# Four row groups at a time for the mixing products of row 0, row 1's transposes in other banks, and a new order of work in an RWKV-6 layer gated by a binarized FFN

**Trace summary.** How to read it: one execution, slowest core, us unless ns; L and a number is a source line. 1 busy time by engine, 2 the same in 40 slices (tenths; PEclk the granted TensorE clock), 3 DMA queues, 4 the chain that set the end, 5 groups by cost and what they waited for, 6 DMA issues and landing times.

```text
span 131.7 us, 3023 instructions; the slowest of 8 cores (130.2 to 131.7 us)
## 1 busy us (share of the span) xinstructions
PE 117.7 (89%) x1237; PEld 74.5 (57%) x1237; DVE 84.4 (64%) x154; ACT 62.8 (48%) x85; POOL 70.2 (53%) x61
## 2 busy tenths in 40 slices
PE   4991299999999999999999999899978899999970
PEld 2440263456543875556657668397555567786550
DVE  0545699497580308879794581634867699668972
ACT  3006064889949431463158569812355642612600
POOL 3030300009999964392649999898455553359100
PEclk9999657999999999999999999999999999999998
DMA  3599999800000000000000000000000000100024
GB/s 113 152 258 321 373 325 258 235 0 7 0 0 0 0 0 5 0 0 5 0 0 7 0 0 7 0 0 5 0 5 0 0 7 0 63 22 0 0 89 150
DMA packets 6269, 7.93 MB, mean 60 GB/s; under 512 B 1776, under 2 KB 5488, under 8 KB 5872
## 3 DMA queue, kind: packets, MB, share of 16 engines
q1 hardware_dynamic: 6256, 7.75, 18.8%
HBM read 6.70 MB, written 1.05 MB: 59 GB/s over the span
## 4 chain that ended last, share of the span: by engine, by line
PE 74%; DVE 8%; DMA 6%; ACT 4%; issue 3%; SPq 1%; POOL 1%; DVEq 0%
PE front_ps L1015 21%; PE proj_ps L1015 19%; PE back_ps L1015 12%; PE hid_ps L1015 10%; PE ffn_ps L1015 9%; DMA xt<-in_x 6%; DVE RK L808 3%; PE back_ps L1026 1%; DVE PT L795 1%; DVE stats L662 1%; ACT hf L353 1%; SPq L314 1%; ACT RK L392 1%; DVE xn L678 1%; PE back_ps L1208 1%
## 5 line engine op out<-in xcount | busy, mean ns | idle before, releaser
L556 POOL TENSOR_TENSOR hl<-hf,hh 128x512 f16<-128x512 f32 x16 | 18.5, 1157 | 22.8 <-ACT sign L455 15.2
L353 ACT ACTIVATE hh<-hid_ps,b_s,alpha 128x512 f16<-128x512 f32 x16 | 12.5, 781 | 20.4 <-PE hid_ps L1015 19.3
L706 DVE SCALAR_TENSOR_TENSOR yy<-front_ps,xb_s,delta 128x512 f32<-128x512 f32 x20 | 14.1, 745 | 7.6 <-issue 5.3
L291 POOL TENSOR_TENSOR yy<-yy,xnT 128x1024 f32<-128x1024 f32 x8 | 17.7, 2230 | 0.0
L547 POOL TENSOR_TENSOR RK<-RK,D 128x256 f32<-128x256 f32 x10 | 8.6, 855 | 14.1 <-PE back_ps L1015 14.1
L1015 PE MATMUL proj_ps<-yy,wp_f 128*128 128x512 f32 x32 | 15.1, 596 | 0.0
L1015 PE MATMUL ffn_ps<-sign,hh 128*128 128x256 f16 x64 | 14.9, 274 | 0.0
L1015 PE MATMUL ffn_ps<-sign,hl 128*128 128x256 f16 x64 | 14.8, 273 | 0.0
L795 DVE COPY_PREDICATED PT<-masks_s,back_ps 128x512 f32<-128x512 uint8 x12 | 10.9, 908 | 3.9 <-PE back_ps L1015 3.9
L1015 PE MATMUL hid_ps<-xh,sign 128*128 128x512 f16 x32 | 12.2, 383 | 0.4 <-ACT hf L353 0.4
L353 ACT ACTIVATE hf<-hid_ps,b_s,alpha 128x512 f32<-128x512 f32 x16 | 12.4, 776 | 0.0
(11 more groups left out here) (109 smaller groups left out, 207.1 us busy)
## 6 DMA issues: line engine op xcount, KB each, us to landing
xt<-in_x SPq DMA_DIRECT2D x2, 512.0 KB, 6.1
w_cols_s<-in_w_cols SPq DMA_DIRECT2D x1, 1024.0 KB, 8.4
vf<-in_w_rows SPq DMA_DIRECT2D x1, 1024.0 KB, 11.0
gate<-in_w_cols SPq DMA_DIRECT2D x1, 1024.0 KB, 13.7
out_y<-xt SPq DMA_DIRECT2D x4, 256.0 KB, 2.2
wx_s<-in_wx SPq DMA_DIRECT2D x1, 640.0 KB, 9.6
wx_s<-in_wx SPq DMA_DIRECT2D x1, 256.0 KB, 6.1
wp_f<-in_wv SPq DMA_DIRECT2D x1, 256.0 KB, 11.9
```

Source lines behind the costliest of these rows:

```text
L291: eng.tensor_tensor(y, y, xnT[:, p, :, 1:T + 1], ALU.add).then_inc(y_ready[o], 1)
L353: last = act.activation(dst[:, m % 2, :], hid_ps[:, :], ACT.Gelu, bias=b1_s[:, m:m + 1], scale=alpha1[:, m:m + 1])
L556: pool.tensor_tensor(hl[:, m % 2, :], hf[:, m % 2, :], hh[:, m % 2, :], ALU.subtract)\
L706: dve.scalar_tensor_tensor(yy[:, o, a * T:(a + 1) * T], front_ps[:, b * T:(b + 1) * T], xb_s[:, a, k:k + 1], delta[:, p, a, :], ALU.add, A ...
```

**Old kernel.**

- device time, median of 3 runs: 134.92 us (134.83 to 137.28)
- the profiled execution's own time: 133.63 us
- span of its slowest core, first to last instruction: 131.7 us
- TensorE busy: 117.7 us (89%)
- VectorE, GpSimd, ScalarE busy: 84.4, 70.2, 62.8 us
- chain of waits, by engine: TensorE 74%, VectorE 8%, DMA 6%, ScalarE 4%, issue 3%
- mean granted TensorE clock, slowest core: 0.970
- granted clock in the fifth, sixth and seventh of 40 slices (13.2 to 23.0 us): 6, 5 and 7 tenths of full speed
- DMA busy, third to eighth slice (6.6 to 26.3 us): about 90%

**Computes.**

```python
xn = layernorm(x)                                  # x: (16, 512, 256)
# recurrent part s
delta = shift_by_one_token(xn) - xn
xp  = tanh((xn + delta * mu0) @ W_x0.T)            # rank product, 5 groups of R = 32
mus = einsum('blnr,hnr->blnh', xp.reshape(.., 5, 32), W_x2.reshape(256, 5, 32)) + x_bias
mu_r, mu_w, mu_k, mu_v, mu_g = ...                 # five mixing products
r = (xn + delta * mu_r) @ W_r.T
w = tanh((xn + delta * mu_w) @ W_w1.T) @ W_w2.T + b_w2
k, v, g = (xn + delta * mu_[kvg]) @ W_[kvg].T
o = rwkv6_scan(r, k, v, -exp(w), bonus)            # 4 heads, state 32 x 64
s = (groupnorm(o) * gn_weight + gn_bias) * silu(g) @ W_o.T
# FFN with binarized weights: mean(|w|) * sign(w) for w1 (1024 x 256) and w2 (256 x 1024)
h = gelu(xn @ bw1.T + b1)
out = x + s * silu(h @ bw2.T + b2)
```

**Patch.** Row 0's mixing products for r, k, v and g of one half of the hidden dimension are now issued as one `mus_quad`: four products on four different groups of 32 rows, into four banks (`front_ps` and `back_ps`). Row 1 still uses pairs. The rank product for w has 64 output rows instead of 128 and places the two halves of the tokens in two column groups; `mus` then takes its two token halves in two steps. Row 1's transposes go to `ffn_ps`, in two halves, behind row 0's rank product. The first loads are split in halves and over two queues, `wx2` is loaded in five smaller pieces, `w1_cols` and `w1_rows` are issued by ScalarE, and the loads that the r and k projections need have a semaphore of their own. Six small products (`fill`) stand before row 0's `rank`. The order of the steps is changed on every engine.

```diff
-        first_loads = [(ident_s, ident), (mu0_s, mu0), (wx0_s, wx0)]
-        rank_loads = [(wx2_s, wx2)]
+        first_loads = [(ident_s, ident), (wx0_s, wx0), (mu0_s, mu0)]
+        rank_loads = [(wx2_s[rows, k, :], wx2[rows, k, :]) for rows, k in
+                      ((slice(0, 4 * R), MW), (slice(0, R), MR), (slice(R, 2 * R), MK),
+                       (slice(2 * R, 3 * R), MV), (slice(3 * R, 4 * R), MG))]
...
+        proj_loads = [(wp_f[:, :, WR], wr), (wp_f[:, :, WK], wk), (u_s, bonus), (planes_s[:, 1:2], low_rows)]
...
+        NPART = 3
+        mix_banks = [front_ps[:, 0:T], front_ps[:, T:2 * T], back_ps[:, 0:T], back_ps[:, T:2 * T]]
...
             # SyncE
-            do(load_x, ROW0)
+            do(load_x, ROW0, 0)
             for dst, src in first_loads: ...
-            do(load_x, ROW1)
+            do(load_x, ROW1, 0)
+            do(load_x, ROW1, 1)
             # then rank_loads, mix_loads
-            sp.dma_start(w1_cols_s[:, :], w1_cols).then_inc(w1_cols_loaded, 16)
-            sp.dma_start(w1_rows_s, w1_rows).then_inc(w1_rows_loaded, 16)
+            for dst, src in proj_loads:
+                sp.dma_start(dst[:], src).then_inc(proj_loaded, 16)
             sp.dma_start(w2_cols_s, w2_cols).then_inc(w2_cols_loaded, 16)
...
             # ScalarE
+            do(load_x, ROW0, 1)
             do(x_out, ROW0)
+            do(load_w1, ROW0)
             do(x_high, ROW0)
-            do(x_out, ROW1)
-            do(sign_in, ROW0)
             do(xp_tanh, ROW0, 0)
             do(xp_tanh, ROW0, 1)
+            do(x_out, ROW1)
+            do(abs_out, ROW0)
+            do(sign_in, ROW0)
+            do(sign_out, ROW0)
+            do(w_tanh, ROW0)
+            do(decay, ROW0)
             do(gelu, ROW0, 0)
-            do(w_tanh, ROW0)
-            do(sign_out, ROW0)
+            do(r_out, ROW0)
...
             # GpSimd
+            do(w2_halve, ROW0)
+            do(mix_sum, ROW0, 1)
+            do(planes, ROW0)
+            do(mix_sum, ROW0, 2)
...
             # VectorE
-            do(ln_stats_step, ROW0)
-            do(ln_apply, ROW0)
-            do(ln_stats_step, ROW1)
-            do(ln_apply, ROW1)
+            do(ln_stats_step, ROW0, 0)
+            do(ln_stats_step, ROW0, 1)
+            do(ln_apply, ROW0, 0)
+            do(ln_apply, ROW0, 1)
+            do(ln_stats_step, ROW1, 0)
+            do(ln_stats_step, ROW1, 1)
             do(shift, ROW0, 0)
             do(mix0, ROW0, 0)
             do(shift, ROW0, 1)
+            do(mix0, ROW0, 1)
+            do(place_ww2, ROW0)
+            do(ln_apply, ROW1, 0)
+            do(ln_apply, ROW1, 1)
...
             # TensorE
             def rank(n, p):
                 for b in range(2):
-                    wait(pe, mixed[b], NMU * p)
+                    wait(pe, mixed[b], NPART * p)
                 for a in range(HB):
                     pe.wait_ge(y0_ready, HB * p + a + 1)
-                    for b in range(2):
-                        last = mm(front_ps[:, b * T:(b + 1) * T], [(wx0_s[:, a, b * P:(b + 1) * P], y0[:, a, :])],
+                    for t in range(2):
+                        last = mm(front_ps[2 * R * t:2 * R * (t + 1), 0:HT],
+                                  [(wx0_s[:, a, 0:2 * R], y0[:, a, t * HT:(t + 1) * HT])],
                                   start=a == 0, stop=a == HB - 1)
...
+                    last = mm(front_ps[:, T:2 * T], [(wx0_s[:, a, P:2 * P], y0[:, a, :])],
+                              start=a == 0, stop=a == HB - 1)
...
+            def mus_parts(p, a, outputs):
                 for t in range(2):
+                    for o in outputs:
+                        b, count = mix_bank(p, o, a)
                         if t == 0:
+                            wait(pe, mixed[b], count - 1)
+                        rows, cols = slice(R * (o - 1), R * o), slice(t * HT, (t + 1) * HT)
+                        last = mm(mix_banks[b][:, cols],
+                                  [(wx2_s[rows, ORDER[o], a * P:(a + 1) * P], xp_s[rows, 1, cols])])
                         if t:
                             last.then_inc(mus_psum[b], 1)
 
+            def mus_quad(n, p, a):
+                mus_parts(p, a, (1, 2, 3, 4))
...
+            def mus(n, p, t):
...
+                for a in range(HB):
+                    rows = slice(R * (2 * t + a), R * (2 * t + a + 1))
+                    last = mm(front_ps[:, a * T + t * HT:a * T + (t + 1) * HT],
+                              [(wx2_s[rows, MW, a * P:(a + 1) * P], xp_s[rows, 0, 0:HT])])
...
+            def fill(n, p, count):
+                for _ in range(count):
+                    mm(front_ps[:, 0:P], [(ew[:, 0:P], ew[:, 0:P])])
...
             warm_up(5)
-            do(x_transpose, ROW0)
-            do(x_transpose, ROW1)
+            do(x_transpose, ROW0, 0)
+            do(x_transpose, ROW0, 1)
+            do(fill, ROW0, 6)
             do(rank, ROW0)
+            do(x_transpose, ROW1, 0)
+            do(mus, ROW0, 0)
+            do(mus, ROW0, 1)
+            do(x_transpose, ROW1, 1)
+            do(mus_quad, ROW0, 0)
+            do(w_rank, ROW0)
+            do(mus_quad, ROW0, 1)
+            do(w_proj, ROW0)
             do(ffn1, ROW0, 0)
-            do(mus, ROW0)
-            do(w_rank, ROW0)
-            do(mus_pair, ROW0, 1, 0)
-            do(ffn1, ROW0, 1)
-            do(w_proj, ROW0)
-            do(mus_pair, ROW0, 1, 1)
-            do(ffn2, ROW0, 0)
-            do(mus_pair, ROW0, 3, 0)
-            do(ffn1, ROW0, 2)
-            do(mus_pair, ROW0, 3, 1)
             do(r_proj, ROW0)
             do(rank, ROW1)
+            do(ffn1, ROW0, 1)
             do(k_proj, ROW0)
...
```

More of the change, by code:

```diff
@@ L182, in rwkv6_gated_ffn @@
         alpha2_sum = sem("alpha2_sum")
-        x_loaded = [sem(f"x_loaded{b}") for b in range(B)]
+        x_loaded = [[sem(f"x_loaded{b}_{h}") for h in range(2)] for b in range(B)]
         ln_stats = sem("ln_stats")
@@ L196, in rwkv6_gated_ffn @@
         xp_ready = sem("xp_ready")
-        mus_psum = [sem(f"mus_psum{b}") for b in range(2)]
-        mixed = [sem(f"mixed{b}") for b in range(2)]
+        mus_psum = [sem(f"mus_psum{b}") for b in range(4)]
+        mus_begun = sem("mus_begun")
+        mixed = [sem(f"mixed{b}") for b in range(4)]
         y_ready = [sem(f"y_ready{o}") for o in range(NMU)]
@@ L360, in xp_tanh @@
                 act.wait_ge(rank_psum, 2 * p + b + 1)
-                for k in range(2):
-                    wait(act, mus_psum[k], NMU * (p - 1) + (NMU if b else 1))
-                act.activation(xp_s[:, b, :], front_ps[:, b * T:(b + 1) * T], ACT.Tanh).then_inc(xp_ready, 1)
+                for k in range(4 if b else 2):
+                    wait(act, mus_psum[k], (NPART if k < 2 else HB) * p if b else p)
+                width = T if b else HT
+                act.activation(xp_s[:, b, 0:width], front_ps[:, b * T:b * T + width], ACT.Tanh).then_inc(xp_ready, 1)
             def w_tanh(n, p):
@@ L479, in _ @@
             do(xp_tanh, ROW1, 1)
+            do(gelu, ROW0, 2)
             do(v_out, ROW0, 0)
-            do(v_out, ROW0, 1)
-            do(g_tanh, ROW0, 0)
             do(gelu, ROW0, 3)
             do(gelu, ROW0, 4)
+            do(gelu, ROW0, 5)
+            do(v_out, ROW0, 1)
+            do(gelu, ROW0, 6)
+            do(g_tanh, ROW0, 0)
+            do(gelu, ROW0, 7)
             do(g_tanh, ROW0, 1)
-            do(gelu, ROW0, 5)
-            do(gelu, ROW0, 6)
+            do(gelu, ROW1, 0)
             do(w_tanh, ROW1)
-            do(gelu, ROW0, 7)
             do(kt_out, ROW0)
             do(decay, ROW1)
-            do(gelu, ROW1, 0)
+            do(gelu, ROW1, 1)
             do(r_out, ROW1)
@@ L495, in _ @@
             do(o_square, ROW0, 1)
+            do(k_out, ROW1)
+            do(gelu, ROW1, 2)
+            do(o_affine, ROW0, 0)
             do(z_tanh, ROW0)
-            do(gelu, ROW1, 1)
-            do(k_out, ROW1)
             do(v_out, ROW1, 0)
+            do(gelu, ROW1, 3)
             do(v_out, ROW1, 1)
-            do(gelu, ROW1, 2)
-            do(gelu, ROW1, 3)
+            do(gelu, ROW1, 4)
             do(g_tanh, ROW1, 0)
-            do(gelu, ROW1, 4)
-            do(o_affine, ROW0, 0)
+            do(gelu, ROW1, 5)
+            do(g_tanh, ROW1, 1)
             do(o_affine, ROW0, 1)
-            do(gelu, ROW1, 5)
+            do(gelu, ROW1, 6)
             do(kt_out, ROW1)
-            do(gelu, ROW1, 6)
             do(gelu, ROW1, 7)
@@ L531, in planes @@
             def planes(n, p):
-                pool.wait_ge(const_loaded, 16 * len(loads))
+                pool.wait_ge(proj_loaded, 16 * len(proj_loads))
                 pool.tensor_scalar(planes_s[:, 0:1], planes_s[:, 1:2], -1.0, 1.0, ALU.mult, ALU.add)\
@@ L604, in z_bias @@
                                    ALU.add).then_inc(zh_ready, 1)
-            do(ln_power, ROW0)
-            do(ln_power, ROW1)
+            do(ln_power, ROW0, 0)
+            do(ln_power, ROW0, 1)
+            do(ln_power, ROW1, 0)
```

(221 more changed lines are left out.)

127 lines of the change are left out of this document (64 added, 63 removed).

**Outcome.** The edit cost 2.0% of the run time.

The changed kernel is slower: 137.5 us against 135.65 us, both medians of 4 runs, ratio 1.0204 with a 95% interval of 1.0142 to 1.0266. The interval leaves open whether that is more or less than 2%. The ratio compares only executions in which no die ran at a lower clock, so it is not the quotient of the two medians. In the profiled executions the slowest core's span went from 131.7 to 135.4 us.

The account below looks back on a forecast made before the run. Loads and VectorE bound the kernel up to 17.66 us, then mostly TensorE. Net 3.8 us by the k projection plus about 0.6 us from row 1's smaller products: 134.9 - 4.4 = 130.5 us, between 126.5 and 135.0.

Parts of the forecast that it names:

- when w2 lands: Load of w2, needed by ScalarE's first pass over it: 13.7 us from its issue, landing put at 21 us.
- the queue on ScalarE and GpSimd: Before row 0's decay tanh, ScalarE does three passes of 1.9 us each; GpSimd's halving, 5.03 us, ends near 28 us.
- The path around the gap: TensorE before the k projection: idle some 5 us; tanh at 27 us, decay at 30, k projection near 35.6.
- The clock behind the gap: TensorE after its idle time: the clock falls in the gap, named without a size of its own.
- the way to slower: w2 lands some 5 us later, the clock falls, delayed FFN steps come between row 1's levels: 138 us.
- Mixing products four at a time: Row 0's mixing on TensorE: four pairs of 1.06 us become two quads, removing about 2.1 us if row groups overlap.
- The smaller rank product: Rank product with a quarter of w's columns less: 2.6 us; row 1's rank product gives 0.8 us.
- The earlier start: Row 0's shift and mixing precede row 1's normalisation: rank product begins near 12 us, ends near 15 instead of 23.
- The later waits: Waits between the later levels, behind the front: may fill or grow by 2 us either way.
- the 0.6 us for row 1's smaller products: Row 1's smaller products: about 0.6 us gained, beside the net 3.8 us at the k projection.
- The steps still owed at the k projection: At the k projection's start, one hidden product and one FFN output step still owed, 1.85 us together.

**Why the prediction was wrong.**

Forecast was 4.4 us faster, 130.5 us; the kernel became 2.0% slower, about 2.7 us, and its 137.5 us lie above the whole range of 126.5 to 135.0.

**The main cause.** In the changed kernel ScalarE does the absolute value of w2 and the signs of w1 and w2 before row 0's decay tanh, and the first of them waits for the load of w2. On the slowest core w2 landed at 26.97 us, so TensorE sat idle 4.96 us until 32.91 us, and then worked 6.4 us at a granted clock of 0.56. With the decay put ahead of that work (and two mixing sums ahead of the halving of w2), and nothing else changed, the ratio to the kernel before fell from 1.0204 to 0.9946: 2.6%, some 3.5 us. The runs show this cause; it is the sign of the result.

**The step that failed: when w2 lands.** The prediction saw the queue on ScalarE and GpSimd, but put the landing at 21 us, the decay's tanh at 27 and the k projection at 35.6. The measured times were 26.97, 32.50 and 43.48. In the kernel before, w2 was issued at 9.21 us and landed at 22.9 (13.7 us later), and the change put more issues ahead of it: twenty, of about 0.5 us each, so that it was issued at 10.84 us, which with 13.7 makes 24.5 us, not 21. Over the eight cores the landing was between 24.7 and 27.0 us. When the big loads were issued as before, w2 landed at 23.3 us, the decay product came 5.92 us behind it as in the changed kernel, and the ratio was 1.0059.

**The path around the gap.** An idle time of some 5 us on TensorE was forecast and 4.96 measured, but all of it lay 5.5 us later, since TensorE's own work in front was through only at 27.95 us, where the forecast's figures put it near 22. That the two errors gave the right gap is luck. Of the 7.9 us that the k projection came late against the forecast, 5.5 had arisen at the tanh; the other 2.4 lie between the two, in products at the low clock (the decay product took 2.04 us and 1.03 before) and in row 1's rank product.

**The clock behind the gap** was named only in the way to slower and had no term in the sum. Extra products that kept TensorE busy ahead of the decay product kept the granted clock at 1.00 and brought the projection of v 1.6 us forward in the trace of the slowest core, some 1.5 of them by the clock; the timed ratio, 1.0152 (1.0086 to 1.0218), overlaps that of the changed kernel and does not fix the size.

**Mixing products four at a time: 2.1 us expected, none found from issuing them so.** They were priced as TensorE's time (1.06 us a pair), but VectorE empties the four banks at 0.7 us each, behind work for row 1, and bounds the stretch. With pairs in place of fours on the order that has the decay ahead, the time from the first mixing step to the decay product was 7.02 us either way, and the median was no worse (132.99 against 133.19 us). TensorE overlapped four row groups in both, so what that overlap is worth by itself stays open.

**The smaller rank product: 2.6 us expected, 3.28 us measured at full clock,** against 3.43 us before for row 1's. A quarter less work gave 0.15 us and not 0.8. The order alternates products in two 64-column groups with a full one of 128 columns. The single instructions of row 1's product show where the saving went. The two 64-column halves do run side by side (they start at 39.27 and 39.28 us), but a pair of halves takes 0.58 us (39.27 to 39.85) and the full product behind it 1.06 (39.85 to 40.91), where two equal 128-column products followed each other every 0.86 us before. In an unbroken row of 64-column products, w's own in the same trace, the same pair takes 0.43 us (23.88 to 24.31). So the loss goes with the alternation. The Trainium skill, "TensorEngine Tiling (Array Packing)", under "Key Properties", says that changing the tiling mode drains TensorE; these times agree in direction, but no run here took the alternation out.

**The earlier start** came, smaller than said. On the slowest core the rank product began at 13.53 us, not 12, and took 4.94 us, again at a low clock (0.66 from 13.5 to 18.5 us; 0.66 over the same product before); the prediction had priced it as at full clock. On four of the eight cores, though, it ran at full clock in 3.35 us, as on core 0:

```profile
13.20 3.35 PE L1054 MATMUL front_ps<-sgt,wx_s 128*64 128x256 f32 x12 [1.99 <-DVE sgt L756]
```

In the kernel before it took 4.2 to 5.7 us, on every core. Whether the six `fill` products or the earlier work did that, no run separates; on the slowest core they did not keep the clock up. Row 0's statistics could start only at 5.69 us, after 4.49 before. VectorE's statistics of row 1, which stand ahead of row 0's shift (9.62 to 12.0 us), took most of the rest.

**The later waits** were right as neither gain nor loss: from v's projection to the end of the last output product it is 83.4 us in the kernel before, in the changed one, and in the one with the decay ahead. All of the difference is made in front of that point, and the 0.6 us for row 1's smaller products did not show behind it. The steps still owed at the k projection cost 1.6 us more than before between k and v, close to the 1.85 forecast.

**What the forecast would have been worth.** With the decay ahead of the work on w2 the k projection began at 36.5 us, close to the 35.6 forecast, but the end was only 0.5% sooner than before. At v's projection the lead was 1 us where 3.8 were forecast: 0.9 us of that were missing at k already, and most of the rest was TensorE's wait until 40.55 us for a gelu that ScalarE reached behind the sign of w2. The last belongs to that run's own order; it was not undone by itself. The prediction's way to slower was a w2 that lands some 5 us later, a low clock behind it, and FFN steps that then cost time between row 1's levels, for 138 us. The first two came true and the third did not, as the equal 83.4 us show, so that the nearly right 138 is in part luck; the mechanism was given too small a chance.

**What to carry to other kernels.**

An engine's list is a queue: before a step that everything waits for is put behind one that waits for a load, work out the landing from the row's issue-to-landing time plus all issues ahead of it, and see what it does if it comes 3 us later. A faster product is worth only as much as the engine that empties its banks lets through. Where two traces take the same time behind some point, look for the cause ahead of it first.

**What the runs showed of the hardware.**

The same load of 1 MB took from 13.7 to 16.1 us from issue to landing in one execution, depending on the core (13.8 on core 0, 16.1 on core 1, 13.7 on core 3), so a wait on it differs by over 2 us within a chip, and the slowest core sets the time. A gap on TensorE of 4.96 us was followed by 6.4 us of work at 0.56 of the full clock, while core 7, which waited 1.29 us, ran the same decay product in 1.10 instead of 2.04 us. The length of the gap alone does not tell: core 3 waited 3.00 us and ran it in 2.04, while in the kernel with five extra products ahead of the gap 3.20 us left the clock at 1.00. Products on four different groups of 32 rows started within 0.03 us of each other. The 12 instructions of the smaller rank product took 3.28 us at full clock, hardly less than the 3.43 us of the 8 of the larger one.
